# One comparison per group of 1024 edges in place of eight per-tile comparisons, in the second layer of a graph network

## The diff under test

The eight `tensor_scalar` comparisons, each of one tile of 128x128 with a column of senders as a per-partition scalar, become one `tensor_tensor` comparison of 128x1024. Its second operand is the 128x8 tensor of senders, each column repeated along 128 elements by a stride of zero. The signal `same_ok` still comes once per group, and the waits ahead are the same.

```diff
                         eng.wait_ge(cols_ok, t.n + 1)
-                        for k in range(GT):
-                            ins = eng.tensor_scalar(same[t.slot][:, P * k:P * k + P], row[t.slot][:, P * k:P * k + P], cols[t.slot][:, k:k + 1], None,
-                                                    ALU.is_equal)
-                        ins.then_inc(same_ok, 1)
+                        tiles = lambda m: m.rearrange("p (k e) -> p k e", e=P)
+                        eng.tensor_tensor(tiles(same[t.slot][:, :]), tiles(row[t.slot][:, :]), bcast(cols[t.slot][:, :], 2, P),
+                                          ALU.is_equal).then_inc(same_ok, 1)
```

## The program it belongs to

```python
def _L1_gnn_ref(x, f_ij, rcut_ij, idx_i, idx_j, W_in, b_in, Wf1, bf1, Wf2, bf2, Wo1, bo1, Wo2, bo2):
    h = x @ W_in + b_in
    Wij = ssp(f_ij @ Wf1 + bf1) @ Wf2 + bf2
    Wij = Wij * rcut_ij[:, None]
    x_ij = h[idx_j] * Wij
    agg = jax.ops.segment_sum(x_ij, idx_i, num_segments=n_atoms)
    out = ssp(agg @ Wo1 + bo1) @ Wo2 + bo2
    return out
...
x = _layernorm(x + _L1_gnn_ref(x, edge_attr_20, edge_weight, src, dst, ...), axis=-1)
```

## Baseline

| what | us |
|---|---|
| median of 3 runs | 7061.0 (7056.62 to 7063.74) |
| span of the profiled execution | 7062.3 |
| the same execution, GpSimd busy | 4669.8 (66%) |
| VectorE busy | 3979.0 (56%) |
| TensorE matmuls busy | 4301.3 (61%) |
| ScalarE busy | 3001.0 (42%) |
| second layer's edge loop, first to last scatter-add | 1856.1 to 3327.4 |

### Profiler output for the unedited kernel

One profiled execution on the slowest core, in us unless ns is written; L12 is line 12 of the kernel. 1 busy time (PEld: TensorE's weight loads), 2 busy tenths in 40 slices (PEclk: granted clock), 3 DMA queues, 4 the chain that ended last, 5 costly groups with the idle time before them and its releaser, 6 DMA issues. The chain is left out here.

```text
span 7062.3 us, 93758 instructions
## 1 busy us (share of the span) xinstructions
PE 4301.3 (61%) x22399; PEld 3449.3 (49%) x22400; DVE 3979.0 (56%) x7279; ACT 3001.0 (42%) x4664; POOL 4669.8 (66%) x3785
## 2 busy tenths in 40 slices
PE   5166666665788888884266666643545666663353
PEld 3033333334566666663256666642544666663352
DVE  9288888884555555553131111126554777776555
ACT  5177777772344444442010000004952555553693
POOL 8578878885488888887237777742535777773355
PEclk5587777775788888887555555557987888886897
DMA  0356655652355555555305555533523666653442
GB/s 9 90 184 186 187 180 184 186 181 56 74 92 94 94 91 92 94 94 79 85 28 130 132 130 129 130 97 91 144 82 96 176 171 174 174 172 92 114 143 71
DMA packets 951606, 848.90 MB, mean 120 GB/s; under 512 B 130040, under 2 KB 803856, under 8 KB 951546
## 3 DMA queue, kind: packets, MB, share of 16 engines
q1 hardware_dynamic: 712634, 582.58, 27.6%
q0 software_dynamic: 199136, 226.81, 17.9%
q10 hardware_dynamic: 39776, 38.80, 1.8%
HBM read 609.37 MB, written 238.50 MB: 120 GB/s over the span
## 5 line engine op out<-in xcount | busy, mean ns | idle before, releaser
L1057 POOL DMA_INDIRECT sums<-fs_total_a,fs_to_a x392 | 615.5, 1570 | 227.7 <-ACT fs_total_a L1074 108.6
L1057 POOL DMA_INDIRECT sums<-fs_total_b,fs_to_b x392 | 618.6, 1578 | 119.7 <-issue 98.4
L433 POOL DMA_INDIRECT G_a<-in_x,idx_a x392 | 504.9, 1288 | 188.0 <-issue 129.8
L433 POOL DMA_INDIRECT G_b<-in_x,idx_b x392 | 499.0, 1273 | 124.0 <-issue 124.0
L1587 POOL TENSOR_TENSOR ws_msg_a<-ws_V_a,scores 128x1024 f32<-128x1024 f32 x98 | 187.6, 1914 | 512.0 <-DMA ws_V_a<-rows 319.1
L433 POOL DMA_INDIRECT ea_G_a<-table,ea_idx_a x392 | 410.2, 1046 | 140.9 <-issue 130.1
L433 POOL DMA_INDIRECT as_G_a<-table_heads,as_idx_a x392 | 376.3, 960 | 139.2 <-issue 118.6
L433 POOL DMA_INDIRECT ea_G_b<-table,ea_idx_b x392 | 377.3, 962 | 119.4 <-issue 119.4
L433 POOL DMA_INDIRECT as_G_b<-table_heads,as_idx_b x392 | 374.1, 954 | 119.4 <-issue 119.4
L1246 PE MATMUL psA<-ed,as_hotT_a 128*128 x1568 | 342.2, 355 | 174.9 <-DVE as_e L1259 152.5
L1504 ACT COPY sm_stage<-psA 112x896 f32<-112x896 f32 x2 | 1.8, 906 | 1043.8 <-PE psA L1484 1043.8
(11 more groups left out here) (415 smaller groups left out, 13231.0 us busy)
## 6 DMA issues: line engine op xcount, KB each, us to landing
ws_V_a<-rows SPq DMA_DIRECT2D x98, 512.0 KB
ws_V_b<-rows SPq DMA_DIRECT2D x98, 512.0 KB
dist_a<-in_ew SPq DMA_DIRECT2D x49, 512.0 KB, 5.9
dist_b<-in_ew SPq DMA_DIRECT2D x49, 512.0 KB
ef_a<-in_ef SPq DMA_DIRECT2D x49, 512.0 KB, 4.1
ef_b<-in_ef SPq DMA_DIRECT2D x49, 512.0 KB
rows<-rows_sb_a SPq DMA_DIRECT2D x49, 512.0 KB
rows<-rows_sb_b SPq DMA_DIRECT2D x49, 512.0 KB, 5.6
```

What stands on the lines that cost most here:

```text
L433: pool.indirect_dma_start(rows[t.slot][:, k * width:(k + 1) * width], None, table, bass.IndirectOffsetOnAxis(ap=idx[t.slot][:, k:k + 1], a ...
L1057: pool.indirect_dma_start(d["sums"][k % NA], bass.IndirectOffsetOnAxis(ap=to[t.slot][:, k:k + 1], axis=0), total[t.slot][:, P * k:P * k + ...
```

## Measured

About level: a run takes 0.44% more time than it did.

The kernel became slower: 7091.81 us (7086.88 to 7093.77, 4 runs) against 7058.81 us (7045.84 to 7063.74, 4 runs), a ratio of 1.0044 with a 95% interval of 1.0029 to 1.0058. That is 33.0 us more.

What follows compares the result with a forecast made beforehand. GpSimd's scatter-adds were taken to bound the second layer's edge loop. VectorE's 40 to 60 us gain would nearly all become waiting, under 1 us lay on the path, and 4 us was counted for sharing: 7057 us, range 7048 to 7065 us.

Steps and rivals of the forecast that it cites:

- GpSimd sets the pace: Second layer's edge loop: scatter-adds busy 503.9 us and idle before them 97.7 us, the engine's whole 600 us window.
- VectorE's gain would only lengthen its wait: Edge loop, line 1019: VectorE gains 40 to 60 us over 98 groups, nearly all of it longer waiting for earlier adds.
- second-order term: Scatter-adds beside VectorE's small comparisons: their 18 us over the median, if from sharing, shrinks by 4 us, at most 18.
- The strongest way to the other side: Long comparison holds up one add per group, 1.99 instead of 1.55 us: 43 us, 7104 us; chance of slower 0.05.

## Review

### Why the prediction was wrong

**The main cause.** The kernel became 33.0 us slower because one scatter-add per group now begins while VectorE runs the long comparison, which reads two tensors from SBUF, and waits for its end: 85 of 784 adds were held up by it, by 31.8 us together, and the busy time of all adds rose from 1234.1 to 1267.3 us, by 33.2 us. GpSimd sets the pace of this loop, so each of these microseconds is one of the kernel's time: in the traces of all eight kernels the loop took 1453 to 1454 us plus what the adds took beyond their median. Runs with the order of VectorE's work changed show that it is the position. With the same comparison behind the product of earlier edges (`earlier`, two f32 tensors in SBUF, 1.22 us) the ratio to the kernel before was 1.0005. With the old eight scalar comparisons behind that product, and the product held back by waits so that an add began inside it, the ratio was 1.0044.

**That GpSimd sets the pace was right.** In 600 us of the loop after the change its adds were busy 505.7 us and idle for 95.3 us. So was the forecast that VectorE's gain would only lengthen its wait: the comparison took 1.225 us, VectorE worked 60.5 us less, and its wait for older adds rose from 592.2 to 678.2 us.

**The step that failed is the second-order term.** The prediction took the 18 us by which the adds exceeded their median, shared them out among VectorE's operations, and counted a gain of 4 us for removing the small comparisons; for what the new comparison would cost the adds its sum had nothing. That treats sharing as a charge per operation. Here an add waits for what is left of the long instruction that it meets. The gain was near the forecast: the adds beside the eight short comparisons had been longer by 0.03 us each, 2.8 us together. The long comparison that replaced them cost 0.37 us each, 31.8 us together, and some 4 us more came from adds that met the operations behind it at other places. The term should have been a loss of 33 us.

**The strongest way to the other side was the way it went.** The prediction had a rival in which the long comparison holds up one add per group. It priced it by an add of 1.99 us, 0.44 us over the median, 43 us for 98 groups, and gave slower a chance of 0.05. It was 0.37 us for 85 adds. The profile of before held more for it than that: adds that met the end of the product of earlier edges were longer by 0.06 us, and one that met it earlier took 2.05 us. A comparison of 1.22 us that begins at 2508.84 us, where the eight began, would have ended at 2510.06 us; the add that begins at 2509.52 us starts to wait 0.13 us later and would have waited the remaining 0.41 us. Laying the new instruction over the timeline of before gives about the measured stall.

**What stays open.** The runs that cut the comparison in eight or two parts, or moved several operations, were slower as well (ratios 1.0054, 1.0071 and 1.0049). In their traces adds held up by the same two instructions waited 46.8, 54.1 and 30.4 us together (5.4 us in the kernel before), but at positions that had not been forecast: the step starts when older adds have landed, and moving one operation moves all behind it. Another 22 to 25 us lay on adds beside VectorE's comparisons of bf16 rows (9.2 us in the kernel before). How much of that belongs to the chip of these runs is not shown, since the kernel before was not profiled on it.

### What to carry to other kernels

Where GpSimd issues indirect DMAs and sets the pace, as here, a VectorE instruction with two tensors in SBUF is not free although VectorE has time to spare: lay it over the timeline and see whether a DMA instruction begins inside it, for that one waited until it ended. One long instruction with two such inputs in place of short ones leaves more for an add to wait for. Order decided as much as form: with the long comparison just behind the start of one add, and an operation with an operand in PSUM at the start of the next, the slowdown was gone. The time came back to that of the kernel before (ratio 1.0005) and not below it, and a forecast of where the operations would come to lie failed in four of the runs.

### What the runs showed of the hardware

- An add held up by the comparison or by the product of earlier edges ended 1.42 to 1.44 us after the instruction that held it, with stalls from 0.04 to 1.25 us; an undisturbed add takes 1.55 us.
- The message product of 1.22 us (one operand in PSUM) and the reduction of 1.21 us held up no add: 82 adds began in the first in the changed kernel, 87 in the second in the kernel before, all at 1.55 us to within 0.02 us.
- A shift of 0.3 us in the start of the product of earlier edges (the median is 3.06 us after the start of VectorE's step in one run and 3.37 us in the other), with no instruction added, went with a move of the ratio of a kernel of 7.1 ms from 0.9999 to 1.0044, since the pattern repeats in nearly all of the 98 groups.
- Adds beside VectorE's two comparisons of bf16 rows were longer as well, although these have only one tensor operand: 101 adds by 0.09 us on average in the kernel before, half of its 18 us of extra time, and 105 by 0.11 us in the changed kernel. In the lines below of the changed kernel the add takes 1.66 us. Ten of the 105 began together with VectorE's maximum, which reads PSUM, and were 0.44 us longer; the comparisons of bf16 rows begin 1.1 us into those adds. Whether they hold up a later part of the add was not tried.

```profile
2507.22 1.40 DVE L984 TENSOR_SCALAR fs_hotT_a<-fs_rel_a,iota_col 128x1024 f32<-128x1024 bf16 x2
...
2507.72 1.66 POOL L1056 DMA_INDIRECT sums<-fs_total_a,fs_to_a  x1 [0.30 <-issue]
```
